# Keeping VectorE's operands of the sheaf pass in PSUM

### Which function is being tuned?

```python
def _householder(params):                    # 6 numbers -> a 4 x 4 rotation
    A = jnp.zeros(params.shape[:-1] + (D, D)).at[..., TI, TJ].set(params) + jnp.eye(D)
    Q, R = jnp.linalg.qr(A)
    s = jnp.sign(jnp.diagonal(R, axis1=-2, axis2=-1))
    return Q * jnp.where(s == 0, 1, s)[..., None, :]
...
xi, xj = xf[col], xf[row]                    # one row of 64 for each edge
Fve = _householder(_mlp(jnp.concatenate([xi, xj], -1), ...))
Fue = _householder(_mlp(jnp.concatenate([xj, xi], -1), ...))
msg = jnp.einsum('eka,ekb,ebh->eah', Fve, Fue, xj.reshape(-1, D, H))
msg = msg * (dis[col] * dis[row])[:, None, None]
agg = jax.ops.segment_sum(msg.reshape(-1, D * H), col, num_segments=n)
```

### What does the change do?

In the sheaf pass five tiles and one half of a sixth move to PSUM: coefficients, reciprocals, the scaled vectors of one side (`ve`), two of the four products of the vector step (`taken`), the rotations (`turns`) and one product term (`term`). They lie in the bank of `mixB` and in the second bank of `psA`. The parameters are read from `parP` in PSUM where an operation would otherwise have two SBUF operands (ScalarE's copy to `par` stays), so TensorE waits for `par_read` before it writes the next ones. The message is now summed term by term: product 0 into `total` (SBUF), each further product into `term` (PSUM), which is added to `total`; before, four products lay in SBUF and were added in three operations as well. The scaling by the reciprocals is two operations in place of one. Since `psA`'s second bank is taken, the sums of all groups of this pass use the first bank, with one more wait on TensorE and the address changed on VectorE. The transposed rows of the next layer's input go through `mixA`, with a wait. The loop edges, handled ahead of the pass, still use SBUF tiles.

```diff
+        diag = sb("diag", [P, 2 * UT, 1])
-        work = sb("work", [P, 4 * UT * C])
+        work = sb("work", [P, 2 * UT * C])
...
+        class Scratch:
+
+            def __init__(self, coefs, inverse, ve, ue, taken, turns, term):
+                self.coefs, self.inverse, self.ve, self.ue = coefs, inverse, ve, ue
+                self.taken, self.turns, self.term = taken, turns, term
+
+        def shaped(t, a, *dims):
+            size = 1
+            for n in dims:
+                size *= n
+            names = "abcd"[:len(dims)]
+            return t[:, a:a + size].rearrange(f"p ({' '.join(names)}) -> p {' '.join(names)}", **dict(zip(names, dims)))
+
+        in_sbuf = Scratch(sc[0], sc[1], vecN[:, 0:UT, :, :], vecN[:, UT:2 * UT, :, :], vecB[:, :, 2:4, :], rot,
+                          work[:, UT * C:2 * UT * C])
+        in_psum = Scratch(shaped(mixB, 0, 2 * UT, D), shaped(mixB, 64, 2 * UT, D), shaped(mixB, 128, UT, D, D),
+                          vecN[:, UT:2 * UT, :, :], shaped(mixB, 256, 2 * UT, 2, D), shaped(mixB, 384, UT, D, D),
+                          psA[:, 512:1024])
...
                     if vec:
+                        held(pe, pe_turns, (par_read, vec.nth(1 + NCH)))
                         parameters(vec.nth(NCH + 1))
                     if add:
                         held(pe, pe_turns, (msg_ready[add.h], add.pairs(3)))
-                        group_sums(SHEAF, add, msg[add.h], C)
+                        held(pe, pe_turns, (added[1 - add.h], add.scaled(4, (add.c + 1) // 2 + 1 + NPAIR * SHEAF)))
+                        group_sums(SHEAF, add, msg[add.h], C, sums[0])
...
-                    ch.add(v.reciprocal(flat(sc_[1]), flat(sc_[2])))
+                    ch.add(v.reciprocal(inverse, sc[2][:, 0:S, :]))
...
-                    tt(sc_[0][:, :, 0:2], p[:, :, 1:3], along(p[:, :, 5], 2, 2), ALU.mult)
-                    ch.add(tt(sc_[0][:, :, 2], p[:, :, 2], p[:, :, 0], ALU.mult))
+                    tt(coefs[:, :, 0:2], q[:, :, 1:3], along(p[:, :, 5], 2, 2), ALU.mult)
+                    ch.add(tt(coefs[:, :, 2], q[:, :, 2], p[:, :, 0], ALU.mult))
...
-                    ch.add(tt(vecN_[:, :, :, :], vecs[h][:, 0:sides_, 0:D, :], along(sc_[1][:, :, :], 3, D), ALU.mult))
+                    tt(ve, sides[:, :, 0, :, :], along(scales[:, :, 0, :], 3, D), ALU.mult)
+                    ch.add(tt(ue, sides[:, :, 1, :, :], along(scales[:, :, 1, :], 3, D), ALU.mult))
...
-                        last = tt(prod_[:, :, a, :, :], along(sides[:, :, 0, a, :], 2, D), sides[:, :, 1, :, :],
-                                  ALU.mult)
+                        last = tt(prod_[:, :, a, :, :], along(ve[:, :, a, :], 2, D), ue, ALU.mult)
...
-                    def product(b):
-                        return tt(products[b], along(rot_[:, :, :, b], 3, H),
+                    def product(b, place):
+                        return tt(place.rearrange("p (t a g) -> p t a g", a=D, g=H), along(turns[:, :, :, b], 3, H),
                                   along(xs_[:, :, b * H:(b + 1) * H], 2, D), ALU.mult)
+
+                    def gather_term(to):
+                        return tt(to, term, total, ALU.add)
...
-                    product(0)
+                    product(0, total)
...
-                    product(1)
+                    ch.add(product(1, term))
...
-                    tt(vecA_[:, :, 0:2, :], base, base, ALU.mult)
+                    tt(vecA_[:, :, 0:2, :], base, base, ALU.mult).then_inc(par_read, 1)
                     ch.add(tt(vecA_[:, :, 2:4, :], base, other, ALU.mult))
...
+                    ch.add(gather_term(total))
...
-                    tt(vecB_[:, :, 0:2, :], other, along(sc_[0][:, :, 0:2], 3, D), ALU.mult)
-                    ch.add(tt(vecB_[:, :, 2:4, :], base, along(sc_[0][:, :, 2:4], 3, D), ALU.mult))
+                    tt(vecB_, other, along(coefs[:, :, 0:2], 3, D), ALU.mult)
+                    ch.add(tt(taken, base, along(coefs[:, :, 2:4], 3, D), ALU.mult))
...
-                    ch.add(tt(low[:, 0:half_], low[:, 0:half_], high[:, 0:half_], ALU.add))
...
-                    ch.add(tt(t[:, :, 1:3, :], vecB_[:, :, 0:2, :], vecB_[:, :, 2:4, :], ALU.subtract))
+                    ch.add(tt(t[:, :, 1:3, :], vecB_, taken, ALU.subtract))
...
-                    ch.add(tt(low[:, half_:], low[:, half_:], high[:, half_:], ALU.add))
...
-                    ch.add(tt(vecA_[:, :, :, :], t[:, :, 0:D, :], t[:, :, 0:D, :], ALU.mult))
+                    ch.add(tt(vecA_, t[:, :, 0:D, :], t[:, :, 0:D, :], ALU.mult))
...
-                    tt(out_.rearrange("p t f -> p (t f)"), low[:, 0:half_], low[:, half_:], ALU.add)\
-                        .then_inc(done, 1)
+                    gather_term(out_.rearrange("p t f -> p (t f)")).then_inc(done, 1)
...
-                    tt(span, span, sums[e.h][0:M, :], ALU.add).then_inc(added[e.h], 1)
+                    place = sums[0 if k == SHEAF else e.h]
+                    tt(span, span, place[0:M, :], ALU.add).then_inc(added[e.h], 1)
...
-                          adding if add_ and mes else None)
+                          adding if add_ and mes else None, scratch=in_psum, raw=parP)
```

More of the change, by code:

```diff
@@ L274, in gnn_kernel @@
         rel_turned, rel_copied, rel_stored = sem("rel_turned"), sem("rel_copied"), pair("rel_stored")
+        par_read = sem("par_read")
         par_copied, norm2_ready, norm_ready = sem("par_copied"), sem("norm2_ready"), sem("norm_ready")
@@ L893, in exponent, with keep_h3 @@
                 nc.scalar.activation(B.rows[:, :, C:2 * C], B.rows[:, :, C:2 * C], ACT.Exp).then_inc(node["exp_out"], 1)
-            def keep_h3(j):
-                put(3, j, "ln_T", hT[0:C, chunk(j)], mixB[0:C, :], "ln_T_copied")
+            def keep_h3(j, place):
+                put(3, j, "ln_T", hT[0:C, chunk(j)], place[0:C, :], "ln_T_copied")
             def keep_h4(j):
@@ L981, in end3 @@
                     std(3, j)
-                    keep_h3(j)
+                    keep_h3(j, mixB)
                 ahead(act, lambda j: stage(3, j, C, 0, all_of(3)), end3)
@@ L1063, in back @@
                     if s == 1:
-                        keep_h3(j)
+                        keep_h3(j, mixA)
                 act.wait_ge(stored, stores(B, SHEAF, NCH))
@@ L1204, in turn_loops, with mix3 @@
                 node_T(2, j, "loop_msg", msg[0], C, "loop_T")
-            def mix3(j):
+            def mix3(j, B):
+                if B.fast:
+                    held(pe, pe_turns, (node["ln_T_copied"], before("ln_T_copied", 3, j)))
                 held(pe, pe_turns, (node["staged"], at("staged", 3, j)), (node["taken"], before("taken", 3, j)))
@@ L1212, in turn_h3 @@
             def turn_h3(j, B):
-                node_T(3, j, "ln", B.hrow, C, "ln_T", mixB)
+                node_T(3, j, "ln", B.hrow, C, "ln_T", mixA if B.fast else mixB)
             def mix4(j):
@@ L1250, in attribute_product, with tile_sums @@
                 mm(edgeP, hreT[:, 0:P], webd[:, :]).then_inc(edge_ready, 1)
-            def tile_sums(h, lhs, M):
+            def tile_sums(h, lhs, M, place=None):
+                place = sums[h] if place is None else place
                 for u in range(UT):
-                    last = mm(sums[h][0:M, :], lhs[:, u, 0:M], onehot[h][:, u, :], start=(u == 0), stop=(u == UT - 1))
+                    last = mm(place[0:M, :], lhs[:, u, 0:M], onehot[h][:, u, :], start=(u == 0), stop=(u == UT - 1))
                 last.then_inc(summed[h], 1)
@@ L1334, in spread @@
                 skewed(step, pe)
-                ahead(pe, mix3, lambda j: turn_h3(j, B))
+                ahead(pe, lambda j: mix3(j, B), lambda j: turn_h3(j, B))
                 edges(LINEAR)
@@ L1345, in sorted_, with group_sums @@
                 B = fast
-                def group_sums(k, e, lhs, M):
+                def group_sums(k, e, lhs, M, place=None):
                     held(pe, pe_turns, (onehot_ready[e.h], e.pairs(1 + NPAIR * k)), (added[e.h], e.summed(k)))
-                    tile_sums(e.h, lhs, M)
+                    tile_sums(e.h, lhs, M, place)
                 def linear(k, M, pieces):
@@ L1415, in sorted_ @@
                 skewed_octets(pe, lambda e: step(e, e.before(1) if e.c else None, e.before(3) if e.c > 2 else None), trail,
-                              lambda s, j: mix3(j) if s == 3 else None,
+                              lambda s, j: mix3(j, B) if s == 3 else None,
                               lambda s, j: turn_h3(j, B) if s == 1 else None)
@@ L1478, in _ @@
             v.tensor_copy(proj[:, 0:C], ident[0:C, 0:C]).then_inc(cleared, 1)
-            for s in [*node.values(), *summed, *added, *xs_copied, *msg_ready, *msg_ready, rel_spread]:
+            for s in [*node.values(), *summed, *added, *xs_copied, *msg_ready, *msg_ready, rel_spread, par_read]:
                 dve.sem_inc(s, 1)
@@ L1548, in flat, with sheaf @@
                 return t[:, :, :].rearrange("p x k -> p (x k)")
[L1550 to L1559, removed]
```

(91 more changed lines are left out.)

### Where does the old version spend its time?

The page is one execution under the profiler, slowest core; times in us unless marked ns, Lnnn a source line. Parts: engine busy times, 40 slices in busy tenths (PEclk is TensorE's granted clock), DMA queues, the critical chain, the costliest instruction groups (busy, mean ns, idle before and its releaser), DMA issues.

```text
span 11445.3 us, 120283 instructions
## 1 busy us (share of the span) xinstructions
PE 6020.4 (53%) x29884; PEld 4915.5 (43%) x29884; DVE 4679.2 (41%) x11086; ACT 2127.1 (19%) x5726; POOL 8402.1 (73%) x8331
## 2 busy tenths in 40 slices
PE   1455554535555555666666666344444445555556
PEld 1444444434444444544444454333333333333334
DVE  4444444412333333778888888122222222222222
ACT  1000000000000001566656665000000001111111
POOL 1777777767777775888888887677777767777775
PEclk9666666656666665555555555555655555666666
DMA  3111111112222221111111111111111111111111
GB/s 39 28 30 29 30 30 29 30 45 58 59 57 59 58 58 41 35 37 37 36 37 37 36 37 35 25 29 28 28 28 28 29 29 33 33 33 33 33 33 37
DMA packets 564019, 420.52 MB, mean 37 GB/s; under 512 B 387497, under 2 KB 430349, under 8 KB 563805
## 3 DMA queue, kind: packets, MB, share of 16 engines
q0 software_dynamic: 266240, 354.95, 14.6%
q1 hardware_dynamic: 297565, 63.57, 2.9%
HBM read 386.36 MB, written 31.53 MB: 37 GB/s over the span
## 4 chain that ended last, share of the span: by engine, by line
POOL 70%; issue 25%; PE 1%; DVE 1%; SPq 1%; ACT 1%; DMA 0%; POOLq 0%; DVEq 0%; ACTq 0%
POOL ringS L764 36%; POOL dstI L764 18%; POOL srcI L764 17%; PE psB L1102 1%; PE psC L1102 0%; PE psC L1111 0%; ACT L847 0%; SPq L470 0%; SPq L510 0%; PE psA L1102 0%; SPq L479 0%; POOLq L318 0%; DVE dstI L1699 0%; POOLq L804 0%; POOLq L317 0%
## 5 line engine op out<-in xcount | busy, mean ns | idle before, releaser
L764 POOL DMA_INDIRECT ringS<-tab_h,ixS x3328 | 3146.3, 945 | 1375.6 <-issue 1012.6
L1102 PE MATMUL psA<-onehot,msg 128*64 128x128 f32 x6656 | 1490.8, 417 | 1031.4 <-DVE onehot L1445 824.2
L1445 DVE TENSOR_TENSOR acc<-acc,psA 64x128 f32 (+2 forms) x1040 | 293.7, 282 | 4167.3 <-PE psA L1102 4149.5
L1102 PE MATMUL psA<-onehot,ringS 128*65 128x128 f32 (+2 forms) x4992 | 1120.2, 417 | 1630.0 <-DMA ringS<-tab_h,ixS 940.9
L764 POOL DMA_INDIRECT srcI<-tab_h,ixS x1664 | 1575.1, 947 | 506.9 <-issue 506.9
L764 POOL DMA_INDIRECT dstI<-tab_h,ixS x1664 | 1572.3, 945 | 507.0 <-issue 507.0
L1102 PEld LDWEIGHTS psA<-onehot,msg 128*64 128x64 f32 x6656 | 1347.3, 225 | 1287.0 <-issue 1275.9
L1102 PEld LDWEIGHTS psA<-onehot,ringS 128*65 128x65 f32 (+2 forms) x4992 | 1030.1, 259 | 1697.4 <-issue 1697.3
L764 POOL DMA_INDIRECT ringS<-tab_sheaf,ixS x832 | 1049.0, 1261 | 334.6 <-issue 253.2
L1445 DVE TENSOR_TENSOR onehot<-psD,rel 128x1024 f32<-128x1024 f32 x832 | 1014.7, 1220 | 248.4 <-issue 248.4
L1102 PE MATMUL psA<-onehot,dstI 128*65 128x128 f32 (+2 forms) x2496 | 561.2, 417 | 780.9 <-DMA dstI<-tab_h,ixS 437.6
(11 more groups left out here) (217 smaller groups left out, 8611.7 us busy)
## 6 DMA issues: line engine op xcount, KB each, us to landing
ringS<-tab_h,ixS POOLq DMA_INDIRECT x3328
srcI<-tab_h,ixS POOLq DMA_INDIRECT x1664
dstI<-tab_h,ixS POOLq DMA_INDIRECT x1664
ringS<-tab_sheaf,ixS POOLq DMA_INDIRECT x832
attr<-in_edge_attr SPq DMA_DIRECT2D x207, 64.0 KB, 1.8
srcI<-tab_sheaf,ixS POOLq DMA_INDIRECT x416
dstI<-tab_sheaf,ixS POOLq DMA_INDIRECT x416
tab_h<-dstI SPq DMA_DIRECT2D x50, 128.0 KB
```

Of the source, the lines that this page charges most:

```text
L764: pool.indirect_dma_start(slot, None, table[:, :], bass.IndirectOffsetOnAxis(ap=index, axis=0))\
L1102: return nc.tensor.matmul(out_, lhsT, rhs, start=start, stop=stop)
L1445: return v.tensor_tensor(out_, a, b, op)
```

### How long did it take before?

| what | value |
|---|---|
| time, median of 3 runs (lowest to highest) | 11441.18 us (11433.11 to 11443.97) |
| the profiled execution: its time, its span | 11447.08 us, 11445.3 us |
| GpSimd (POOL) busy | 8402.1 us, 73% of the span |
| TensorE (PE) busy | 6020.4 us, 53% |
| VectorE (DVE) busy | 4679.2 us, 41% |
| ScalarE (ACT) busy | 2127.1 us, 19% |
| chain that ended last, by engine | POOL 70%, issue 25%, PE 1%, DVE 1% |
| VectorE, busy tenths in 40 slices of 286 us | 4444444412333333778888888122222222222222 |
| GpSimd, the same | 1777777767777775888888887677777767777775 |

### What happened to the run time?

The kernel now needs 1.2% less time.

The changed kernel takes 11301.29 us (median of 4 runs, 11296.83 to 11305.46) against 11440.81 us before (4 runs): ratio 0.9879, 95% interval 0.9862 to 0.9896, or 139.5 us less. The forecast was 300 us less. The profiled execution's span is 11295.0 us.

A forecast was written before the change was run, and what follows sets the result against it. GpSimd was taken to bound the sheaf pass, then VectorE: 10.2 us busy, 0.2 added and some 0.8 of waits give about 11.2 us a group against 12.67. Over 208 groups that saves 300 us: 11,140 us, 8 in 10 between 11,000 and 11,320.

The forecast's parts named there:

- GpSimd bounded the sheaf pass, through gathers that VectorE held up: Sheaf pass: GpSimd takes 12.67 us a group; gathers last 1261 ns, not 945, beside VectorE work with two SBUF operands.
- VectorE's work with two SBUF operands is the cause, whichever operation it is: Sheaf pass: VectorE with two SBUF operands keeps GpSimd from SBUF; one PSUM operand in most operations cures it.
- A ceiling of 557 us for freed gathers, which VectorE then cuts short: Sheaf pass: any cure gains at most 208 groups x 2.67 = 557 us; VectorE then becomes the limit.
- The added operation costs about 0.2 us a group: Sheaf pass, VectorE: splitting the scaling by the reciprocals adds one small operation, about 0.2 us, and takes none away.
- VectorE would keep 0.8 us of waits a group: Sheaf pass: some 0.8 us of VectorE's waits for ScalarE and TensorE, which it cannot all lose.
- 0.3 us too much work: Sheaf pass: the forecast's VectorE work, 10.2 us busy a group plus about 0.2 us for the added operation.
- 11.2 us a group: Sheaf pass: forecast pace after the change, at VectorE's limit, against 12.67 us before.
- The single bank for the sums costs nothing: Sheaf pass: using one bank twice for the sums costs nothing, since the add ends before the next messages are ready.

### Why was the prediction right in direction and twice too large?

- **GpSimd bounded the sheaf pass, through gathers that VectorE held up: right.** Before, a gather of the pass took 1261 ns against 945 ns in the other passes; after, 947 ns. With all scratch tiles back in SBUF and the order of operations left as changed, gathers took 1270 to 1408 ns by ring buffer and the kernel 11525 us (ratio 1.0047 to before, where the change has 0.9879), so it is the place of the operands and not the new order. The Trainium skill, page "SBUF — State Buffer", section "Who interferes with whom", says that a VectorE instruction with two SBUF inputs contends with a GpSimd instruction that reads SBUF, and one with at most one such input, outside the modes that use both of VectorE's port pairs, does not. The traces agree: with the product term alone in PSUM, a gather over an add with one PSUM operand takes 0.94 us, and one over a product and the operation behind it, both with two SBUF inputs, 1.48 us.
- **VectorE's work with two SBUF operands is the cause, whichever operation it is: right, but it could be sharper.** One gather a group, 205 of 1664, took over 2 us, beside the run of operations around the adds. One PSUM operand in the adds alone removed all of these and gave 0.95% of the 1.21%.
- **A ceiling of 557 us for freed gathers, which VectorE then cuts short: right.** After, GpSimd has idle time released by VectorE's messages, which it did not have before, and a group takes 12.01 us where eight free gathers with their issue need 10.0.
- **The added operation costs about 0.2 us a group: right for itself (0.15 us), not seen in the sum.** VectorE is busy 10.13 us a group before and 10.12 after (1530.87 us over 1209 / 8 groups, 1600.72 over 1266 / 8).
- **VectorE would keep 0.8 us of waits a group: this is the step that failed.** It kept 1.89 us. That is 1.1 us x 208 = 227 us too little waiting, partly offset by the 0.3 us too much work; 12.01 in place of 11.2 us a group is 168 us, about the 160 us that the gain fell short. The 0.8 was set without a row behind it, as if most of VectorE's 2.4 us of idle time would go once the gathers were free. Before, 1.24 us of it was a wait for ScalarE's copies of the parameters, and ScalarE itself waited 2.98 us a group for gathered rows; that cause went (4.6 us in 158 groups), and another took its place. ScalarE now waits in every group for VectorE's last dot product, and VectorE then waits 0.95 us a group for the copies that ScalarE makes behind it. The forecast did not add up this round trip, though its operations stand in the trace before with the same times (square root 0.25 us, Relu 1.04 us).
- **The main cause of the measured outcome** is therefore this: PSUM operands freed GpSimd entirely (947 ns a gather), which gave the 139.5 us, and the pass then ran at the pace of VectorE and its round trip over ScalarE: last dot product, square root, a Relu of 1.04 us, copies, next coefficients. With that Relu moved ahead of the square root, the changed kernel fell to 11202 us, 124 us below the 11,326 us that its ratio gives on that chip; the same exchange in the kernel before gave 11456 against 11465 us (ratio 0.9991, interval 0.9981 to 1.0001). So most of the 160 us that were missing lay in this round trip, and it cost nothing while GpSimd bounded the pass. Of the 1.89 us of waits the exchange took away 0.55; the rest is the remaining 0.60 us for the same copies, and waits of some groups only: for the node work that is dealt out among the groups, and 49.8 us in 18 waits ahead of the reciprocal in which the profile shows nothing waited for. No run took these apart.
- **The single bank for the sums costs nothing:** not tested by itself. With everything in SBUF the bank, the new order and the waits together cost 0.47%, about 60 us, in a pass that GpSimd bounds, and longer gathers account for 65. In the kernel after, VectorE waits 20.8 us in 1900 ahead of the add to `acc` (3.5 before), none of it shown as waiting for the sums.
- **The range.** The measured 11,301 us lies just inside the stated 11,000 to 11,320 us. That is owed to the width of the range, since the sum missed the term that decided the outcome.

### What carries over to other kernels?

When GpSimd issues gathers beside a busy VectorE, compare the gather's mean in that pass with another pass; if it is longer, look in the timeline for runs of VectorE operations with two SBUF inputs, and give first the long adds among them one operand in PSUM. Before pricing the relief of one engine, list the waits of the engine that comes next, in the kernel before, and follow each back to what held up the engine waited for; but these waits don't show what a round trip between that engine and a third will cost once the relieved engine no longer holds either of them up. Add that trip up from its operations: from the last operation that one engine does for the other to the first that needs the answer, less the work that can be done meanwhile. In an engine that runs in order, put work that waits for nothing ahead of the operation that waits for the other engine, and not between that and what the other engine needs next.

### What did the runs show of the hardware that was not expected?

A gather was held up for longer than any one VectorE operation lasts, across a run of them. In the kernel before (timeline):

```profile
5612.30 0.48 DVE L1445 TENSOR_TENSOR vecB<-vecs,sc 128x128 f32<-128x128 f32 x2
5612.58 2.77 POOL L764 DMA_INDIRECT dstI<-tab_sheaf,ixS  x1 [0.31 <-issue]
5612.71 0.68 DVE L1445 TENSOR_TENSOR work<-work 128x512 f32<-128x512 f32 x1
```

From 4800 to 5500 us, counted over the timeline, the 46 gathers that had `vecB` running beside them 0.1 us after their start took 2.77 us on average and at most 2.78: 1.83 us of waiting, about the run of operations that follows `vecB` until the add to `acc`, which reads PSUM; the longest of these takes 0.68 us. Those that had one of the four products beside them at that point took 1.24 us on average (88 of them), although the products last longer in sum and have two SBUF inputs as well; what sets them apart was not tried. VectorE itself lost no time: an add took 0.68 us whether a gather waited or not.
